# Loading and splitting W1 in another order at the start of a bag-of-ids recommender kernel

**Trace summary.** The page is one execution under the profiler, slowest core; times in us unless marked ns, Lnnn a source line. Parts: engine busy times, 40 slices in busy tenths (PEclk is TensorE's granted clock), DMA queues, the critical chain, the costliest instruction groups (busy, mean ns, idle before and its releaser), DMA issues.

```text
span 150.2 us, 3472 instructions
## 1 busy us (share of the span) xinstructions
PE 140.5 (94%) x1482; PEld 109.2 (73%) x1482; DVE 117.8 (78%) x122; ACT 67.0 (45%) x117; POOL 0.9 (1%) x7
## 2 busy tenths in 40 slices
PE   5939987999999999999999999999999999999991
PEld 5815565887788687868786878687868787888841
DVE  0879999999999999969997899789978996210032
ACT  4024984769815452545245524543454334431020
POOL 2000000000000000000000000000000000000000
PEclk9996997799999999999999999999999999999999
DMA  4999992000000020002000200020002000200004
GB/s 119 276 289 289 348 345 100 4 0 0 4 0 0 4 87 0 7 0 85 4 0 0 90 0 0 0 85 0 0 0 85 0 0 4 85 4 0 0 0 171
DMA packets 7349, 9.34 MB, mean 62 GB/s; under 512 B 638, under 2 KB 5958, under 8 KB 7338
## 3 DMA queue, kind: packets, MB, share of 16 engines
q1 hardware_dynamic: 6906, 8.21, 16.9%
q10 hardware_dynamic: 432, 0.96, 2.4%
HBM read 6.61 MB, written 2.56 MB: 61 GB/s over the span
## 4 chain that ended last, share of the span: by engine, by line
PE 85%; ACT 6%; DMA 5%; DVE 0%; issue 0%; SPq 0%; DVEq 0%
PE acc L436 44%; PE counts L414 16%; PE fin L471 10%; DMA w_place<-w 5%; PE acc L454 5%; PE fin L508 3%; ACT bits L342 3%; ACT w_parts L327 3%; PE acc L449 2%; PE acc L465 1%; PE counts L471 1%; PE acc L508 1%; PE fin L509 1%; DVE y L310 0%; PE acc L509 0%
## 5 line engine op out<-in xcount | busy, mean ns | idle before, releaser
L221 DVE TENSOR_TENSOR hot<-lows,digit 100x4096 bf16<-100x4096 bf16 x32 | 73.0, 2282 | 0.0
L436 PE MATMUL acc<-w_parts,bits 128*128 128x512 f32 x280 | 70.5, 399 | 0.0
L342 ACT ACTIVATE bits<-counts 128x640 fp32r<-128x640 f32 x64 | 42.3, 703 | 53.4 <-PE counts L414 53.3
L436 PEld LDWEIGHTS acc<-w_parts,bits 128*128 128x128 f32 x280 | 50.7, 188 | 9.7
L414 PEld LDWEIGHTS counts<-hot 100*128 100x128 bf16 x1024 | 29.5, 97 | 9.0 <-issue 7.5
L414 PE MATMUL counts<-hot 100*128 100x40 bf16 x1024 | 32.1, 181 | 1.1 <-ACT bits L342 1.1
L221 DVE TENSOR_TENSOR hot<-highs,digit 100x1280 bf16<-100x1280 bf16 x32 | 26.1, 816 | 0.0
L471 PE MATMUL fin<-w_s,hT 128*128 128x512 f32 (+1 forms) x56 | 16.4, 431 | 0.0
L471 PEld LDWEIGHTS fin<-w_s,hT 128*128 128x128 f32 x56 | 9.3, 190 | 6.4 <-issue 5.8
L327 ACT ACTIVATE w_parts<-w_place 128x1024 fp32r<-128x1024 f32 x10 | 10.6, 1061 | 7.3 <-DMA w_place<-w 7.3
L249 DVE TENSOR_TENSOR h<-acc,h_high 128x256 f32<-128x256 f32 x8 | 3.3, 417 | 13.1 <-ACT h_high L351 13.1
(11 more groups left out here) (31 smaller groups left out, 41.2 us busy)
## 6 DMA issues: line engine op xcount, KB each, us to landing
w_place<-w SPq DMA_DIRECT2D x10, 512.0 KB, 10.5
out<-y SPq DMA_DIRECT2D x7, 312.5 KB, 2.5
w_s<-w ACTq DMA_DIRECT2D x1, 625.0 KB, 4.4
b_s<-b ACTq DMA_DIRECT2D x1, 312.5 KB, 8.3
ids_i<-ids SPq DMA_DIRECT2D x1, 300.0 KB
out<-y SPq DMA_DIRECT2D x1, 256.0 KB, 2.1
ids_i<-ids SPq DMA_DIRECT2D x2, 50.0 KB
out<-y SPq DMA_DIRECT2D x1, 56.5 KB, 1.9
```

Source lines behind the costliest of these rows:

```text
L221: last = nc.vector.tensor_tensor(hot[:, step, :, at:at + n].rearrange("m b (v w) -> m b v w", w=2), digits[:, rows, :].unsqueeze(2).broadc ...
L342: nc.scalar.activation(rows.rearrange("p k (x b) -> p x k b", x=2), counts[:, step % COUNT_SLOTS, :, 0:ROWS_PER_BANK * HI] .rearrange("p x ...
L436: last = nc.tensor.matmul(acc[:, half * BANK:(half + 1) * BANK], bits[:, half, k, :], w_parts[:, k].rearrange("p x d -> p (x d)"), start=( ...
```

**Old kernel.**

| what | value |
|---|---|
| median of 3 runs | 152.04 us (150.96 to 152.6) |
| the profiled execution's own time | 151.96 us |
| its span | 150.2 us |
| TensorE (PE) busy | 140.5 us, 94% of the span |
| VectorE (DVE) busy | 117.8 us, 78% |
| ScalarE (ACT) busy | 67.0 us, 45% |
| share of PE in the chain that ended last | 85% |
| PE busy, granted clock, 10.0 to 14.0 us | 3.93 us, 0.59 |
| PE busy, granted clock, 20.7 to 23.5 us | 1.49 of 2.80 us, 1.00 |
| PE busy, granted clock, 23.5 to 31.2 us | 7.67 of 7.70 us, 0.78 |
| PE busy, granted clock, 42.1 to 52.3 us | 10.20 of 10.20 us, 1.00 |
| warm-up matmuls on PE (L516, 24 records) | 5.5 us, from 1.72 us on |
| ACT, one piece of bits out of counts (L342) | 703 ns |
| ACT, one chunk rounded (L327) | 1061 ns |
| DVE, one low part of a chunk (L241) | 1214 ns |

**Computes.**

```python
bipr = jnp.zeros((b, n + 1), jnp.float32)
bipr = bipr.at[jnp.arange(b)[:, None], x].set(1.0)
bipr = bipr[:, :-1]              # [1024, 5000]
h = bipr @ W1.T + b1             # W1 [256, 5000]
return h @ W2.T + b2             # W2 [625, 256]
```

**Modification.** W1's place in SBUF is laid out chunk by chunk, so a partition's part of a chunk is one run of 4 KB where it was four runs of 1 KB. The small tensors (W2, b1, b2), which ScalarE's queue loaded from the start, are now loaded by SyncE's queue behind W1. TensorE makes four low parts where it made three, and tile 0 takes six chunks whole where it took four. VectorE makes all one-hots of tile 0, then those of tile 1, and cuts ids into digits only between and after them; ScalarE widens the high digits of tile 1 after the last `bits` of tile 0, VectorE the low digits. Five matmuls that nothing reads stand ahead of tile 0's first layer. In turn 0 the counts stand at other places among the first layer's matmuls.

```diff
-PE_CHUNKS = [0, 1, 2]
+PE_CHUNKS = [0, 1, 2, 3]
-DVE_SPLITS = [[3, 4, 5], [6, 7], [8, 9], []]
-FIRST_TILE = [[0, 1], [6, 7], [8], [9], [2, 3, 4, 5]]
-WHOLE_CHUNKS = [6, 7, 8, 9]
+DVE_SPLITS = [[4, 5], [6, 7], [8, 9], []]
+FIRST_TILE = [[0, 1, 2], [4], [5], [6], [7, 8, 9, 3]]
+WHOLE_CHUNKS = [4, 5, 6, 7, 8, 9]
+WARM_KEEP = 5
 HI_BEFORE = [11, 20, 28, 34]
+HI_BEFORE_FIRST = [11, 22, 34, 40]
...
-        with nc.sbuf_tensor("w1_place", [P, HI, 2, D], f32) as w1_place:
-            w1_s = w1_place[:, :, 1, :]
-        w_parts = sb("w_parts", [P, HI, 2, D], f32r)
+        with nc.sbuf_tensor("w1_place", [P, CHUNKS, 2, CHUNK_HI, D], f32) as w1_place:
+            w1_s = w1_place[:, :, 1, :, :]
+        w_parts = sb("w_parts", [P, CHUNKS, 2, CHUNK_HI, D], f32r)
...
+                sp.dma_start(w1_s[:, c], w1[:, c * CHUNK_HI:(c + 1) * CHUNK_HI, :]).then_inc(w_landed[c], 16)
+            sp.dma_start(w2_s[:, :, :], w2).then_inc(small_landed, 16)
...
# VectorE, start
-            one_hot(0, 0)
+            for step in range(HOT_STEPS):
+                one_hot(0, step)
             dve.wait_ge(ids_landed[1], 16)
...
+            for part in range(4):
+                cut(1, part)
+            widen(nc.vector.tensor_copy, 1, lows_i, lows).then_inc(first_digits_ready, 1)
+            dve.wait_ge(first_digits_ready, 2)
             for step in range(HOT_STEPS):
                 one_hot_again(1, step)
...
# ScalarE, start
             split_high(0)
             split_high(1)
+            split_high(2)
+            take_low(0)
+            split_high(3)
+            take_low(1)
             to_bits(0, 0, 0, fresh=True)
-            take_low(0)
             to_bits(0, 0, 1, fresh=True)
-            split_high(2)
+            take_low(2)
             to_bits(0, 0, 2, fresh=True)
-            widen_tile(1)
             to_bits(0, 0, 3, fresh=True)
...
+            split_high(4)
+            take_low(3)
+            to_bits(0, 0, 4, fresh=True)
+            to_bits(0, 0, 5, fresh=True)
+            to_bits(0, 0, 6, fresh=True)
+            to_bits(0, 0, 7, fresh=True)
+            widen_tile(1, highs_alone=True)
...
# TensorE, start
+            subtract_high(0)
             for n in range(COUNT_STEPS // 2):
-                if n < len(PE_CHUNKS):
-                    subtract_high(PE_CHUNKS[n])
+                if n + 1 < len(PE_CHUNKS):
+                    subtract_high(PE_CHUNKS[n + 1])
                 count(0, 2 * n, first=True)
                 count(0, 2 * n + 1, first=True)
+            pe.wait_ge(w_low_pe, len(PE_CHUNKS))
+            for _ in range(WARM_KEEP):
+                nc.tensor.matmul(fin[:, 0:P], ident[:, :], ident[:, :], start=True, stop=True)
             first_layer_begins(0, fresh=True)
```

More of the change, by code:

```diff
@@ L82, in recommender, with part_pair @@
         bits = sb("bits", [P, 2, HI, TILE], f32r)
-        with nc.sbuf_tensor("w1_place", [P, HI, 2, D], f32) as w1_place:
-            w1_s = w1_place[:, :, 1, :]
-        w_parts = sb("w_parts", [P, HI, 2, D], f32r)
+        with nc.sbuf_tensor("w1_place", [P, CHUNKS, 2, CHUNK_HI, D], f32) as w1_place:
+            w1_s = w1_place[:, :, 1, :, :]
+        w_parts = sb("w_parts", [P, CHUNKS, 2, CHUNK_HI, D], f32r)
+        def part_pair(k):
+            return w_parts[:, k // CHUNK_HI, :, k % CHUNK_HI, :]
         w2_s = sb("w2_s", [P, D_HALVES, CLASSES], f32)
@@ L151, in turns, with widen @@
                 turn(pair * 2 + first + 1, 0, **how)
-        def widen(copy, t):
+        def widen(copy, t, ints, to):
             rows = bass.ds(t * TILE, TILE)
-            for ints, to in ((lows_i, lows), (ids_i, highs)):
-                last = copy(to[:, rows, :], ints[:, rows].unsqueeze(2).broadcast_to([IDS, TILE, 2]))
-            return last
+            return copy(to[:, rows, :], ints[:, rows].unsqueeze(2).broadcast_to([IDS, TILE, 2]))
         block = ctx.enter_context(nc.Block())
@@ L165, in _ @@
             for c in range(CHUNKS):
[L166 to L170, removed]
+                if c % 2 == 0 and c // 2 < len(pieces):
+                    lo, hi = pieces[c // 2]
+                    sp.dma_start(ids_i[:, lo:hi], ids[:, lo:hi]).then_inc(ids_landed[c // 2], 16)
+                sp.dma_start(w1_s[:, c], w1[:, c * CHUNK_HI:(c + 1) * CHUNK_HI, :]).then_inc(w_landed[c], 16)
+            sp.dma_start(w2_s[:, :, :], w2).then_inc(small_landed, 16)
+            sp.dma_start(b1_s[:, :], b1).then_inc(small_landed, 16)
+            sp.dma_start(b2_s[:, :], b2.broadcast_to([P, CLASSES])).then_inc(small_landed, 16)
             def store(t, half, lo=0, hi=CLASSES):
@@ L235, in split_low @@
             def split_low(c):
-                ks = slice(c * CHUNK_HI, (c + 1) * CHUNK_HI)
                 dve.wait_ge(w_high_ready, c + 1)
@@ L240, in split_low @@
                     dve.wait_ge(w1_used, WHOLE_CHUNKS.index(c) + 1)
-                nc.vector.tensor_tensor(w_parts[:, ks, 1, :], w1_s[:, ks, :],
-                                        w_parts[:, ks, 0, :].bitcast(f32), ALU.subtract)\
+                nc.vector.tensor_tensor(w_parts[:, c, 1], w1_s[:, c], w_parts[:, c, 0].bitcast(f32), ALU.subtract)\
                     .then_inc(w_low_dve, 1)
@@ L263, in turn @@
                         split_low(c)
-                    if cuts:
+                    if cuts and not first:
                         if step < 3:
@@ L271, in turn @@
                         add_halves(t, half, first)
+                if first:
+                    for part in range(4):
+                        cut(t + 3, part)
                 finish(t, half, fresh or first)
@@ L278, in _ @@
             dve.wait_ge(digits_int, 1)
-            widen(nc.vector.tensor_copy, 0).then_inc(first_digits_ready, 1)
+            widen(nc.vector.tensor_copy, 0, lows_i, lows)
+            widen(nc.vector.tensor_copy, 0, ids_i, highs).then_inc(first_digits_ready, 1)
             dve.wait_ge(first_digits_ready, 1)
-            one_hot(0, 0)
+            for step in range(HOT_STEPS):
+                one_hot(0, step)
             dve.wait_ge(ids_landed[1], 16)
[L283 to L290, removed]
+            for part in range(4):
+                cut(1, part)
+            widen(nc.vector.tensor_copy, 1, lows_i, lows).then_inc(first_digits_ready, 1)
+            dve.wait_ge(first_digits_ready, 2)
             for step in range(HOT_STEPS):
                 one_hot_again(1, step)
[L293 to L296, removed]
+            dve.wait_ge(ids_landed[2], 16)
+            for part in range(4):
+                cut(2, part)
             dve.wait_ge(small_landed, 3 * 16)
@@ L314, in _, with copy, widen_tile @@
         def _(act):
[L315 to L319, removed]
+            def copy(to, ints):
+                return nc.scalar.activation(to, ints, ACT.Copy)
+            def widen_tile(t, highs_alone=False):
                 act.wait_ge(digits_int, t + 1)
-                widen(lambda to, ints: nc.scalar.activation(to, ints, ACT.Copy), t).then_inc(digits_ready, 1)
+                if not highs_alone:
+                    widen(copy, t, lows_i, lows)
+                widen(copy, t, ids_i, highs).then_inc(digits_ready, 1)
             def split_high(c):
-                ks = slice(c * CHUNK_HI, (c + 1) * CHUNK_HI)
                 act.wait_ge(w_landed[c], 16)
-                nc.scalar.activation(w_parts[:, ks, 0, :], w1_s[:, ks, :], ACT.Copy).then_inc(w_high_ready, 1)
+                nc.scalar.activation(w_parts[:, c, 0], w1_s[:, c], ACT.Copy).then_inc(w_high_ready, 1)
             def take_low(c):
                 act.wait_ge(w_diff, PE_CHUNKS.index(c) + 1)
-                nc.scalar.activation(w_parts[:, c * CHUNK_HI:(c + 1) * CHUNK_HI, 1, :],
+                nc.scalar.activation(w_parts[:, c, 1],
                                      diff(c)[:, :].rearrange("p (k d) -> p k d", d=D), ACT.Copy)\
@@ L369, in turn @@
                         take_hT(t, half)
-                    if bits_too and widen_too and step == 3:
+                    if bits_too and widen_too and step == (7 if first else 3):
                         widen_tile(t + 3)
@@ L376, in _ @@
             split_high(1)
+            split_high(2)
+            take_low(0)
+            split_high(3)
+            take_low(1)
             to_bits(0, 0, 0, fresh=True)
-            take_low(0)
             to_bits(0, 0, 1, fresh=True)
-            split_high(2)
+            take_low(2)
             to_bits(0, 0, 2, fresh=True)
-            widen_tile(1)
             to_bits(0, 0, 3, fresh=True)
[L384 to L387, removed]
+            split_high(4)
[5 more added lines that the diff above has]
+            widen_tile(1, highs_alone=True)
             for step in range(COUNT_STEPS):
-                if step == 3:
-                    widen_tile(2)
                 to_bits(1, 1, step, fresh=True)
-                if step < 7:
-                    split_high(step + 3)
+                if step < 5:
+                    split_high(step + 5)
+            widen_tile(2)
```

(27 more changed lines are left out.)

**Outcome.** Slower: a run takes 1.2% more time than it did.

The changed kernel takes 152.79 us (median of 10 runs, 152.38 to 154.58) against 151.66 us for the kernel before in the same comparison (10 runs, 150.29 to 152.6). The medians differ by 1.13 us, 0.7%; the ratio of the means is 1.0115, 95% interval 1.0063 to 1.0167. So the changed kernel is slower, by about 1%. Seven of its ten runs lie at 152.38 to 153.15 us; three lie near 154.5 us and show a mean granted clock of 0.989 where the others show 1.0. The ratio counts these three and leaves out the slowest run of the kernel before (152.6 us).

A forecast was written before the change was run, and what follows sets the result against it. The prediction took VectorE as the new limit, with turn 0 beginning as before and a stall of about 0.5 us at tile 3's first one-hot: 152.04 + 0 + 0.5, near 152.5 us, range 150.0 to 154.5 us.

The forecast's parts named there:

- The first chunk: Head, load of W1: the first chunk, alone on the queue, lands near 5 us instead of 8.85 us.
- Subtraction: Head, TensorE: subtraction begins when the warm-up ends, at 7.25 us instead of 10.07 us, with no idle before it.
- The chain of subtractions and bits: Head, tile 0: four subtractions and the bits between them put tile 0's last bits near 22.5 us.
- tile 1's one-hots: Head, VectorE: they wait for high digits ScalarE widens, near 23 us; four at 2.94 us end near 34.8 us.
- turn 0 would begin at 42.1 us: End of head: counts 0.9 us and four chunks 6.4 us after the one-hots bring TensorE to 42.1 us, as before.
- turn 0 as long as before: Tail, TensorE: turn 0 takes 14.9 us of work after its first matmul, as in the kernel before.
- one stall of 0.5 us at tile 3's first one-hot: Tail: VectorE delivers tile 3's first one-hot near 60 us, TensorE wants it at 59.5 us; about 0.5 us lost.
- The faster way that was named: Head, tile 0: bits and high digits come 2 us sooner, TensorE instead of VectorE bounds tile 0; 150 us.

**Why the prediction was right, and where its steps were not.**

Forecast were 152.5 us, in 150.0 to 154.5 us; measured were 152.79 us. That it came so near is luck. Two errors of its terms cancelled: one in the head, all that stands ahead of turn 0's first matmul, and one in the tail, all behind that moment. The sum also started from 152.04 us for the kernel before, which took 151.66 us in the comparison with the changed kernel, so that the change was put at 0.5 us and measured at 1.1 us.

**Main cause.** The change makes turn 0 begin 1.65 us sooner (40.48 us instead of 42.13 us) and makes what follows 2.45 us longer (110.52 us instead of 108.07 us from there to the end of the span), in the two profiled executions. The 2.45 us come from two new waits of TensorE, 1.07 and 0.95 us long, with what each loses beside them, since in a row a matmul starts some 0.15 us before the end of those ahead of it; by the second wait's end 2.35 us are lost. First, the last counts of turn 0 were moved behind all 40 first-layer matmuls, so nothing is left to do while ScalarE turns the last counts into bits, and TensorE stands for 1.07 us before turn 1; before, six matmuls (about 1.4 us) followed the last counts and covered it. Second, the cutting of tile 3's ids went behind turn 0's one-hots and its widening behind turn 0's last bits, so VectorE stands 2.20 us for the high digits, and TensorE 0.95 us for the first one-hots made of them. The waits hang together, since the widening stands behind those last bits. With the counts alone put back the kernel took 151.33 us, and the stretch from turn 0 on shrank by 1.36 us; with the cuts and the widening alone put back it took 151.58 us, and the stretch shrank by 1.20 us; with both put back it was 108.09 us, as before the change.

**Head: right.** The first chunk was put near 5 us, without a row for it, once the small tensors wait behind W1; ScalarE begins rounding it at 5.28 us, where it was 8.87 us. That the small tensors were the reason wasn't tried alone. Subtraction was put right behind the warm-up, at 7.25 us, with no idle and no slow clock; it begins at 6.48 us, since the warm-up took 4.70 us instead of 5.49 us, and the profiled execution has neither of the two stretches (clock 0.59 over 4.0 us, 0.78 over 7.7 us) that lost the kernel before 4.0 x 0.41 + 7.7 x 0.22 = 3.3 us of full clock, by estimate.

**Head: the term that was mis-sized.** The chain of subtractions and bits was put at 22.5 us and tile 1's one-hots at 23 to 34.8 us, so that turn 0 would begin at 42.1 us "as before". The bits were done at 20.97 us, the one-hots began at 21.41 us, and turn 0 began at 40.48 us. The order was right: VectorE did bound tile 0's first layer. The start of the one-hots was put 1.6 us too late; some 0.5 to 0.7 us of that goes with the shorter warm-up, since in three traces with a warm-up of 5.49 us they began at 21.91 to 22.09 us. Giving VectorE the high digits of tile 1 as well, so that it needn't wait 4.03 us for them, brought turn 0 forward by only 0.47 us, since ScalarE's bits and the rounding of W1 between them bind next.

**Head: what the gain hangs on.** In three of the seven kept traces of the changed kernel and its variants the clock fell to 0.50 from about 21 us for some 3 us. There turn 0 begins at 41.91 to 42.10 us, almost where it begins in the kernel before, and near the forecast, but for another reason: behind the slow matmuls TensorE waits for ScalarE's bits (0.16 and 0.29 us in one of them), not for VectorE. In the four without that fall it begins at 40.01 to 40.48 us. So the head's gain is seen only where the clock holds.

**Tail: the step that failed.** The prediction had turn 0 as long as before and one stall of 0.5 us at tile 3's first one-hot. It saw that the cuts had moved, but it took VectorE's work for the limit; the one-hots waited for ScalarE's widening, which the change puts behind the last bits of turn 0, and the stall was 0.95 us. The wait before turn 1, 1.07 us, was put at nothing, though the diff shows it: the last entry of the list of counts is 40, the number of matmuls.

**The faster way that was named**, bits and high digits 2 us sooner, TensorE as the bound of tile 0 and 150 us, came in part: they were 1.5 to 1.7 us sooner, VectorE stayed the bound, and the tail took the gain back. With the counts, the cuts and the widening put back, the fastest run took 150.87 us.

**Why some runs are 154.5 us.** Three of ten runs of the changed kernel show a mean clock of 0.989 and took that long; they left no trace, so the cause is argued from its variants. It is hardly the new wait before turn 1: with that wait made 2.01 us long the clock behind it stayed at 1.00 and the tail grew by only the added 1 us, and with that wait filled by matmuls one run of six still took 154.42 us. That run's profile has the granted clock at 0.50 from about 21 to 24 us, in and behind the five matmuls that were put there to keep TensorE busy. With both waits undone it also fell there, and that run took 151.76 us; the two of its four runs with a mean clock of 0.999 and 1.0 took 150.87 and 151.08 us. The fall itself lies ahead of everything that was changed in these variants' tails.

**Open.** How much of the head's gain belongs to the order of the loads and how much to the 4 KB runs was not tried apart. The Trainium skill, "DMA: Bandwidth & Descriptors", Specifications, gives 512 B as the smallest transfer for line rate; by that, runs of 1 KB were already long enough. The rates of the two traces don't bear that out as they stand: from 14 to 20.7 us, 348 GB/s before and 388 GB/s after, and SyncE issued a load of W1 in 1.36 us at the median before and in 0.43 us after. But small tensors are among the loads of the second stretch, and no run changed one thing alone. What brings the clock down in some executions of the same kernel stays open too.

**What to carry to other kernels.**

When an interleaved schedule is moved, keep some independent matmuls behind the last one whose result another engine must finish: here 1.4 us of them hid a handoff for which TensorE otherwise stood 1.07 us. When work is deferred off an engine "because it isn't needed yet", follow it to its next consumer on the other engines; here the cuts were cheap for VectorE, but the widening behind them ended up after the last bits. And measure head and tail of a pipeline apart: between the two profiled executions the span moved by 0.8 us, its parts by -1.65 and +2.45 us.

**What the runs showed of the hardware.**

The granted clock fell to 0.50 for some 3 us in the head of three profiled executions (with counts, cuts and widening put back; with the wait before turn 1 made longer; with that wait filled), always from about 21 us, behind a stretch from 18 to 20 us in which TensorE was busy for 1.02 to 1.03 us. It didn't fall in four others with the same 0.97 us wait there (busy for 1.02 to 1.32 us). In the three the 24 records of the warm-up took 5.49 us, in the four 4.52 to 4.70 us. The kernel before had 5.49 us too, and two falls. Why the length of the warm-up goes with a later fall isn't shown. The five matmuls that nothing reads, ahead of tile 0's first layer (1.36 us at full clock), did not prevent the fall. The Trainium skill, "TensorE: Matmul & The Clock Gate", Part 1, names the two levels, 1.2 and 2.4 GHz, and calls the point of change run-variable; these traces agree on the levels, with 0.50 and 1.00. On the point of change they show only the lengths of the warm-up, since the profile gives its granted clock as 1.00 throughout.

A wait of 2.01 us before turn 1, behind 16 us in which TensorE was busy without a gap, was not followed by a fall: the granted clock was 1.00 from 58 to 70 us.
